# A graph network's prologue without its barrier: edges of the first superchunk alone, x in three lots on two queues, the own part's bias on TensorE

### What is the reference?

```python
h = relu(layernorm(x))
row = [src, self]; col = [dst, self]; ew = [1 ... 1, 2 ... 2]
reduced = segment_sum(h[col] * ew[:, None], row) / segment_sum(1, row)
x = x + relu(concatenate([reduced, h], 1) @ kernel + bias)
h = relu(layernorm(x))
q = h[src] @ Wq.T + bq; k = h[dst] @ Wk.T + bk; v = h[dst] @ Wv.T + bv     # 8 heads of 16
a = exp(clip(einsum(q, k) / 4, -10, 10))
out = segment_sum(a / (segment_sum(a, src)[src] + 1e-8) * v, src) + h
x = x + layernorm(out) * gamma + beta
```

### What was edited?

The first block and its barrier go. The edge arrays move from a tensor of their own into the later rows of the gather ring `got`, behind the rows that hold x at the start. The SyncE queue loads `src` and the first two of three lots of x; the ScalarE queue loads the weights, the last lot of x and `dst`. VectorE works up only the first 122 columns of the edges before the sorting of superchunk 0 (`bin_numbers(0, T)`, `payloads(0, T)`) and the other 1442 columns after its placing steps; the gather that first overwrites the edge arrays waits for that (`s_taken`). The normalisation's statistics are taken in three lots, with the square root of each on ScalarE, placed before, between and behind the first pairs. Four pairs are now beside the digits, and the placing steps carry pairs from number 11 on where they carried them from 7 on. The bias of the own part is added by TensorE, as a product of a row of ones with the bias row into the same bank, and the SyncE queue stores the own part. The zeroing of two DRAM buffers is issued behind the first base rows, and GpSimd's second set of constants waits for the first one-hots.

```diff
-    s_x = sem("s_x")
+    s_x = [sem(f"s_xin{i}") for i in range(3)]
...
-    with ExitStack() as phase:
-        src_i = sbp(phase, "src_i", [P, COLS], I32)
-        dst_e = sbp(phase, "dst_e", [P, COLS], I32)
...
-        with nc.Block() as block:
-            c_pool = Count(sem("s_const"))
...
-            @block.sync
-                sp.wait_ge(s_pad, 2)
...
-                sp.dma_start(xs0[:, 0:BINS - 1, :],
-                             x[0:head, :].rearrange("(n p) f -> p n f", p=P)).then_inc(s_x, 16)
-                sp.dma_start(xs0[0:LAST_NODES, BINS - 1, :], x[head:N_NODES, :]).then_inc(s_x, 16)
...
-                a.wait_ge(s_wl, 16 * 5)
...
-                v.wait_ge(s_edge, 64)
-                v.wait_ge(s_pad, 2)
-                c.inc(v.tensor_scalar(out=tmp_i[:, :], in0=src_i[:, :], scalar1=7, scalar2=None,
-                                      op0=ALU.arith_shift_right))
-                after(v, c)
-                c.inc(v.tensor_copy(bin_b[:, :], tmp_i[:, :]))
...
+    edges = got[:, :, :].rearrange("p a b -> p (a b)")[:, 2 * BINS * D:2 * BINS * D + 6 * COLS].bitcast(I32)\
+        .rearrange("p (k c) -> p k c", c=COLS)
+    src_i, dst_e, tmp_i = edges[:, 0, :], edges[:, 1, :], edges[:, 2, :]
+    FIRST_OVER_EDGES = 2 * BINS * D // ROW
...
+    x_lots = [(0, 16), (16, 32), (32, BINS)]
+    CONSTS = 13
...
-        NEXT = 4 + len(first_ranks)
+        beside = list(range(4 + len(first_ranks), 8 + len(first_ranks)))
+        NEXT = beside[-1] + 1
...
             @block.sync
             def _(sp):
+                sp.wait_ge(s_pad, 2)
+                sp.dma_start(src_i[:, 0:FULL], src[0:FULL * P].rearrange("(p c) -> p c", c=FULL)).then_inc(s_src, 16)
...
+                sp.wait_ge(s_pad, 3)
+                for i in range(2):
+                    n0, n1 = x_lots[i]
+                    sp.dma_start(xs0[:, n0:n1, :], x[n0 * P:n1 * P, :].rearrange("(n p) f -> p n f", p=P))\
+                      .then_inc(s_x[i], 16)
                 sp.wait_ge(s_zset, 1)
                 for i in range(2):
                     sp.dma_start(base_d[i, :, :, :].rearrange("l (g b) t -> (l g) (b t)", b=RB), zero_h)\
                       .then_inc(s_zero, 16)
-                for i in range(2):
-                    sp.dma_start(local_d[i, P * P:LOCAL].rearrange("(p c) -> p c", c=P), zeros[0:T, 0:P].bitcast(I32))\
-                      .then_inc(s_zero, 16)
-                slots_at = bins_d.rearrange("(r c) -> r c", c=P)
-                sp.dma_start(slots_at[BINS * CAPT:BINS * CAPT + P, :], zeros[:, 0:P].bitcast(I32)).then_inc(s_zero, 16)
-                sp.wait_ge(s_zero, 16 * 5)
+                sp.wait_ge(s_zero, 16 * 2)
...
                 base_rows(0)
+                for i in range(2):
+                    sp.dma_start(local_d[i, P * P:LOCAL].rearrange("(p c) -> p c", c=P), zeros[0:T, 0:P].bitcast(I32))\
+                      .then_inc(s_zero, 16)
+                slots_at = bins_d.rearrange("(r c) -> r c", c=P)
+                sp.dma_start(slots_at[BINS * CAPT:BINS * CAPT + P, :], zeros[:, 0:P].bitcast(I32)).then_inc(s_zero, 16)
+                for w in range(PAIRS):
+                    m = len(nodes(w))
+                    sp.wait_ge(s_oc, w + 1)
+                    sp.dma_start(own_view[:, 2 * w:2 * w + m, :], own_s[:, w % OWN, 0:m, :])\
+                      .then_inc(s_ownw[w % OWN], 16)
                 base_rows(1)
...
-                c = Count(sem("s_gc"))
-                iota = lambda t, **k: c.inc(g.iota(t, allow_small_or_imprecise_dtypes=True, **k))
+                c_pool = Count(s_const)
+                first = lambda t, **k: c_pool.inc(g.iota(t, allow_small_or_imprecise_dtypes=True, **k))
+                first(iota_b[:, :, :], pattern=[[1, BINS], [0, OB]], base=0, channel_multiplier=0)
...
+                g.memset(zeros, 0.0).then_inc(s_zset, 1)
+                c_pool.inc(g.memset(acc[:, :, D:W0], 1.0))
+                c_pool.inc(g.memset(one_row[:, :], 1.0))
+                first(iota_l[:, :], pattern=[[1, P]], base=0, channel_multiplier=0)
+                first(iota1[:, :], pattern=[[1, P]], base=1, channel_multiplier=0)
+                first(my_lane[:, :], pattern=[[1, 1]], base=-1, channel_multiplier=-1)
+                first(tcol_less[:, :], pattern=[[1, 1]], base=-1, channel_multiplier=1)
+                first(tcol[:, :], pattern=[[1, 1]], base=0, channel_multiplier=1)
+                assert c_pool.n == CONSTS
+                after(g, c_pool)
+                g.wait_ge(s_oh, 1)
+
+                c = c_pool
+                iota = first
...
-                def own_bias(u):
-                    m = len(nodes(u))
-                    g.wait_ge(s_oc, u + 1)
-                    g.tensor_tensor(out=own_s[:, u % OWN, 0:m, :], in0=own_s[:, u % OWN, 0:m, :],
-                                    in1=b0_b[:, :].unsqueeze(1).to_broadcast([P, m, D]), op=ALU.add).then_inc(s_ob, 1)
...
-                    own_bias(u)
                     split_low(u)
...
+                        if k == 0 and a <= FIRST_OVER_EDGES < b:
+                            g.wait_ge(s_taken, 1)
...
+                def bin_numbers(a, b):
+                    c.inc(v.tensor_scalar(out=tmp_i[:, a:b], in0=src_i[:, a:b], scalar1=7, scalar2=None,
+                                          op0=ALU.arith_shift_right))
+                    after(v, c)
+                    c.inc(v.tensor_copy(bin_b[:, a:b], tmp_i[:, a:b]))
+                    c.inc(v.tensor_scalar(out=src_i[:, a:b], in0=src_i[:, a:b], scalar1=P - 1, scalar2=None,
+                                          op0=ALU.bitwise_and))
+                    after(v, c)
+
+                def payloads(a, b):
+                    c.inc(v.tensor_scalar(out=tmp_i[:, a:b], in0=dst_e[:, a:b], scalar1=10, scalar2=None,
+                                          op0=ALU.arith_shift_right))
+                    c.inc(v.tensor_scalar(out=src_i[:, a:b], in0=src_i[:, a:b], scalar1=8.0, scalar2=8.0,
+                                          op0=ALU.mult, op1=ALU.add))
+                    c.inc(v.tensor_scalar(out=dst_e[:, a:b], in0=dst_e[:, a:b], scalar1=1023, scalar2=None,
+                                          op0=ALU.bitwise_and))
+                    after(v, c)
+                    c.inc(v.tensor_tensor(out=pcs[:, 1, a:b], in0=src_i[:, a:b], in1=tmp_i[:, a:b], op=ALU.add))
+                    c.inc(v.tensor_copy(pcs[:, 0, a:b], dst_e[:, a:b]))
+                    after(v, c)
...
+                def digits(k, beside=()):
                     m = tiles_of(k)
                     v.wait_ge(s_rankr, RANK_GROUPS * (k + 1))
                     c.inc(v.tensor_reduce(out=pos[:, 0:m], in_=posg[:, :, 0:m].rearrange("p g t -> p t g"),
                                           axis=AX.X, op=ALU.max))
+                    for u in beside[0:2]:
+                        pair(u)
                     after(v, c)
...
+                    for u in beside[2:3]:
+                        pair(u)
...
+                    for u in beside[3:4]:
+                        pair(u)
...
+                def normalise(i):
+                    n0, n1 = x_lots[i]
+                    v.wait_ge(s_x[i], 32 if n1 == BINS else 16)
...
+                def scale(i):
+                    n0, n1 = x_lots[i]
+                    v.wait_ge(s_root0, i + 1)
+                    c.inc(v.reciprocal(out=rstd[:, n0:n1], in_=rstd[:, n0:n1]))
...
+                v.wait_ge(s_src, 32)
+                v.wait_ge(s_pad, 2)
+                bin_numbers(0, T)
+                v.wait_ge(s_const, 1)
                 bins_one_hot(0)
+                v.wait_ge(s_const, CONSTS)
+                normalise(0)
+                scale(0)
                 block_counts(0)
-                scale()
                 bases(0)
-                for u in range(4):
-                    pair(u)
+                normalise(1)
+                scale(1)
+                pair(3)
+                normalise(2)
+                scale(2)
                 v.wait_ge(s_more, 1)
                 for u, lot in first_ranks:
                     ranks(0, lot)
                     pair(u)
-                digits(0)
+                    if u == 4:
+                        v.wait_ge(s_edge, 32)
+                        payloads(0, T)
+                digits(0, beside)
...
+                bin_numbers(T, COLS)
                 bins_one_hot(1)
                 rows_of_slots(0)
                 cut_rows(0)
+                payloads(T, COLS)
+                v.sem_inc(s_taken, 1)
                 block_counts(1)
                 bases(1)
                 bins_one_hot(2)
...
-                            ins = t.matmul(bank[6][:, 2 * i * D:2 * (i + 1) * D], hT[:, (u - 1) % 2, i, :],
-                                           k0_s[:, :, :].rearrange("p a f -> p (a f)"), start=True, stop=True)
+                            t.matmul(bank[6][:, 2 * i * D:2 * (i + 1) * D], hT[:, (u - 1) % 2, i, :],
```

(150 more changed lines are left out.)

### What does the profiler show before the change?

The page is one execution under the profiler, slowest core; times in us unless marked ns, Lnnn a source line. Parts: engine busy times, 40 slices in busy tenths (PEclk is TensorE's granted clock), DMA queues, the critical chain, the costliest instruction groups (busy, mean ns, idle before and its releaser), DMA issues. The chain is left out here.

```text
span 4504.0 us, 77412 instructions
## 1 busy us (share of the span) xinstructions
PE 2526.6 (56%) x19172; PEld 2133.5 (47%) x19172; DVE 3082.9 (68%) x8516; ACT 2055.9 (46%) x5988; POOL 3312.1 (74%) x3364
## 2 busy tenths in 40 slices
PE   5655555545545555544355666666666666666662
PEld 3444444434444444433334555555555555555551
DVE  7766666666667666655376777777777777777777
ACT  4343553543553543644544444444444444444442
POOL 4777777777777777777747777777777777777774
PEclk9666666666657666666566556566566655656665
DMA  3333433433433332433434444454444444444444
GB/s 97 105 85 86 103 91 83 103 93 80 103 96 77 103 96 75 104 98 96 94 113 117 132 132 133 132 134 130 134 131 133 132 133 132 132 131 134 132 131 59
DMA packets 258609, 496.15 MB, mean 110 GB/s; under 512 B 73651, under 2 KB 168363, under 8 KB 258188
## 3 DMA queue, kind: packets, MB, share of 16 engines
q0 software_dynamic: 153968, 371.50, 31.6%
q1 hardware_dynamic: 96700, 116.10, 9.5%
q10 hardware_dynamic: 7520, 3.61, 0.3%
HBM read 471.43 MB, written 59.32 MB: 118 GB/s over the span
## 5 line engine op out<-in xcount | busy, mean ns | idle before, releaser
L550 POOL DMA_INDIRECT got<-hk_table,dst x1563 | 1630.6, 1043 | 503.6 <-issue 462.5
L1502 POOL DMA_INDIRECT kv<-kv_table,dst_i x1611 | 1523.2, 946 | 491.6 <-issue 490.2
L1022 PE MATMUL bank<-got,oh 128*128 x2187 | 596.0, 282 | 962.9 <-issue 405.3
L782 DVE TENSOR_TENSOR acc<-acc,bank 128x129 f32 x2187 | 635.3, 290 | 661.3 <-PE bank L1024 220.1
L1653 PE MATMUL bank<-q,ohT 128*128 x4833 | 560.9, 293 | 766.5 <-DVE prod L1522 717.4
L1653 PEld LDWEIGHTS bank<-q,ohT 128*128 128x128 bf16 x4833 | 442.1, 132 | 908.1 <-issue 565.0
L1663 PE MATMUL bank<-wv_s,oh_f 128*128 128x136 f32 x3222 | 814.7, 418 | 9.2 <-DVE wv_s L1543 9.2
L1022 PEld LDWEIGHTS bank<-got,oh 128*128 128x128 bf16 x2187 | 280.7, 128 | 1080.8 <-issue 898.6
L1663 PEld LDWEIGHTS bank<-wv_s,oh_f 128*128 128x128 f32 x3222 | 708.1, 307 | 10.3 <-DVE wv_s L1543 10.2
L1119 ACT ACTIVATE away<-iota,negx 128x128 bf16<-128x128 f32 x2187 | 707.3, 386 | 0.0
L1125 ACT ACTIVATE oh<-away 128x384 bf16<-128x384 bf16 x733 | 383.2, 523 | 594.1 <-PE bank L1024 562.3
(11 more groups left out here) (216 smaller groups left out, 3234.2 us busy)
## 6 DMA issues: line engine op xcount, KB each, us to landing
lane_r<-lane_of_slot SPq DMA_DIRECT2D x269, 192.0 KB, 3.3
slots_by_bin<-sorted_chunk SPq DMA_DIRECT2D x637, 61.0 KB
kv<-kv_table,dst_i POOLq DMA_INDIRECT x1611
got<-hk_table,dst POOLq DMA_INDIRECT x1563
kv_table<-qkv SPq DMA_DIRECT2D x12, 512.0 KB, 2.9
hk_table<-hk POOLq DMA_DIRECT2D x6, 772.0 KB, 5.4
own_part<-oh ACTq DMA_DIRECT2D x24, 128.0 KB, 1.8
out<-o SPq DMA_DIRECT2D x12, 256.0 KB
```

The costliest lines, as they stand in the source:

```text
L550: g.indirect_dma_start(out=got[:, (tile0[k] + t) % RING0, :], out_offset=None, in_=hk_d, in_offset=bass.IndirectOffsetOnAxis(dst0[:, k % 2 ...
L782: v.tensor_tensor(out=o, in0=o, in1=total0(u)[:, i * W0:(i + 1) * W0], op=ALU.add)\
L1022: t.matmul(o, w, low, start=True, stop=False)
L1502: g.indirect_dma_start(out=kv[:, r, i, :], out_offset=None, in_=kv_d, in_offset=bass.IndirectOffsetOnAxis(dst_i[:, t:t + 1], 0))\
```

### How fast was the old version?

| | before |
|---|---|
| median of 3 runs | 4501.15 us |
| the profiled execution, its time | 4506.02 us |
| its span in the profile | 4504.0 us |
| GpSimd busy | 3312.1 us (74%) |
| VectorE busy | 3082.9 us (68%) |
| TensorE matmul busy | 2526.6 us (56%) |
| ScalarE busy | 2055.9 us (46%) |
| mean granted TensorE clock | 0.628 |

### What was expected?

GpSimd issue bounds the gather stage, so prologue gains count whole: -12 - 4 - 5 + 2.5 = -18.5 us, first gather near 120 us. Forecast 4483 us, 8 times in 10 between 4474 and 4493.

### What happened to the run time?

The kernel needs nearly the same time, 0.21% more.

The kernel is slower: 4512.08 us (median of 36 runs) against 4502.81 us (37 runs) of the kernel before, measured on the same chips; the ratio is 1.0021 with a 95% interval of 1.0016 to 1.0027, so 7 to 12 us are lost. The profiled execution spans 4513.3 us.

A forecast was written before the change was run, and what follows sets the result against it.

The forecast's parts named there:

- the price of the bias product: Placing steps: TensorE pays about half of the 1.03 us product more per pair; early pairs lengthen, with no number given.
- its 12 us: Prologue: of the 18 us before the barrier falls, 12 us counted as kept at the start of the digits.
- start of the digits: Prologue without the barrier: digits start at about 52 us instead of 64.34 us, a gain of 12 us.
- digits to first value product (four pairs beside them): Digits stage: four node pairs beside the digits add some 2.5 us to VectorE.
- first to 16th value product: Fifteen placing steps: each 0.25 us shorter, 4 us in sum.
- 16th to last value product: Last six placing steps: most pair work gone, 0.8 us less each, 5 us in sum.
- first gather (the sum): End of the prologue: terms sum to -18.5 us, first gather near 120 us instead of 138.91 us.
- The gather stage takes whatever the prologue gains: Stage after the prologue: GpSimd issue-bound, about 1.34 us a gather, so each microsecond gained at the first gather reaches the end.
- VectorE limits the placing steps: Placing steps: VectorE is the limit; GpSimd's 1.44 us bias add, lying over the 1.41 us value product, goes; TensorE's loop next.
- The strongest way to slower: TensorE's pair loop limits: 0.5 us more in 25 pairs, twice that in seven cold, late x; 4512 us; slower 0.03.

### Why was the prediction wrong?

The main cause of the measured outcome is the bias product over a single row of TensorE's array. Done alone in the kernel before, it made it slower by 0.40% (first gather at 158.1 instead of 138.9 us). Taken out of the changed kernel, with the bias back on GpSimd, it left a kernel that is 0.26% faster than before (first gather at 121.2 us). With 128 rows in place of one the whole change is 0.67% faster (113.8 us). The weight loads on either side of the one-row product have to wait, 0.65 and 0.23 us each time, and TensorE's products stay at their long durations until 97 us. Waits put around a 128-row product did the same and a little more (long durations until 95.8 us, first gather at 155.5 us, in one run).

The step that failed is the price of the bias product. For the placing steps the prediction put TensorE's extra work at about half of the 1.03 us product for each pair; for the early pairs it said that the new products lengthen them, inside its 12 us and with no number. Measured, an early pair grew by 1.75 us (3.16 to 4.91 us). At the short durations the table and bias products of a pair took 2.12 us (106.47 to 108.59 us) where the table products alone took 1.03 us: 1.09 us more, twice the estimate. With the bias product over 128 rows they took 1.55 us (75.36 to 76.91 us), 0.52 us more. So half was right for a product whose weight loads are hidden, and these were not.

The sum, term by term. Each stretch is taken from the digits' start and the starts of VectorE's value products; minus is a gain against the kernel before:

| | forecast | after | 128 rows |
|---|---|---|---|
| start of the digits | -12 us | +1.3 us | -13.3 us |
| digits to first value product (four pairs beside them) | +2.5 us | +8.7 us | +2.3 us |
| first to 16th value product | -4 us | +7.2 us | -7.7 us |
| 16th to last value product | -5 us | -5.9 us | -5.2 us |
| last value product to first gather | | -1.3 us | -1.3 us |
| first gather (the sum) | -18.5 us | +9.9 us | -25.1 us |

The largest miss is the first row. With the bias product over 128 rows every term came out near its forecast or better, and the kernel took 4476.38 us, inside the range that was given for this one. The plan for the barrier, the edges and the pairs was sound; one term spoiled it.

Point by point:

- *The gather stage takes whatever the prologue gains, because GpSimd's issue bounds it.* Right. From first to last gather the seven kernels that were run (before, after and five variants) took 2124.7 to 2132.9 us, while the first gather moved between 109.3 and 158.1 us. The time followed the first gather within about 4 us: the changed kernel lost 9.9 us there and about 9 us in time.
- *The digits begin 12 us earlier.* Wrong as it stands: 65.64 instead of 64.34 us. With the bias on GpSimd they begin at 48.10 us, 16.2 us earlier, so the part on barrier, edges and lots was right and even too careful. x came in time (VectorE waited 0.96 us for the first lot), `src` was there at 7.88 us. What ate the gain was the early pairs, 1.75 us each: the ranks are interleaved with them, and VectorE waited 3.3 to 4.1 us for the ranks behind each.
- *TensorE pays about half of the 1.03 us product more for each pair.* The mis-sized term, as said above. The estimate counted columns at the short durations. It left out that each of a pair's two bias products breaks the run of weight loads, and that TensorE was at its lower level, where one of them takes 0.79 us and not 0.48 us.
- *VectorE limits the placing steps, and 0.25 us goes with GpSimd's add.* Wrong for this kernel, where VectorE waited 0.62 us in each step for the placing products of TensorE. At the short durations a step took 3.24 us, on average as before (3.21 us, from three steps of 3.07 us and one of 3.64 us). The loss lies in the second and third step, still at the long durations: the first three steps took 14.1 us instead of 6.1 us. Nor was the value product the operation that GpSimd's add lengthened: it stayed at 1.41 us. `rest` was, 0.95 to 0.41 us. With no bias on either engine, or with the product over 128 rows, a step took about 2.54 us, 0.67 us less than the 3.21 us: the gain was there, and larger than forecast.
- *Four pairs beside the digits cost VectorE 2.5 us.* In the changed kernel they cost more, because they were TensorE's: from the start of the digits to the first placing product on TensorE it took 23.5 us (9.8 us before) with one row and 12.4 us with 128.
- *The last six placing steps lose most of their pair work and gain 5 us.* Right: 5.9 us. The last bias product starts at 133.2 us, before them.
- *The strongest way to slower: the pair loop through TensorE becomes the limit; 4512 us.* The mechanism is what happened. That the time agrees is luck: the sum had 0.5 us more a pair, 1 us in cold ones, and lots of x that come late, and the pairs paid up to 1.75 us while the lots were not late. It was given a chance of 3%. The trace of the kernel before had its condition: TensorE's table product in the early pairs already waited for ScalarE in a loop of 3.16 us through one bank, so anything added to that loop was on the path. What was missing is the price of a product that follows one over another number of rows.

The Trainium skill, "TensorE: Matmul & The Clock Gate", the table of "Why this matters for your kernels", says that a single product over 32 rows takes the same time as one over 128. The traces agree, down to one row, where the weight loads wait in both cases: 0.79 us with one row, 0.80 us with 128. What the single row cost is not its own time but the waits of the loads around it. Its Part 3 ("The mechanism") states that weight loads overlap running products only when their row groups differ; in the 128-row run they overlapped (a load at 22.61 us under a product of 22.05 to 23.24 us) though both take all rows, and with one row they did not. The measurement decides. Its Part 1 says that TensorE runs at 1.2 GHz unless it has been busy; the durations until 97 us agree with the lower level, though the busy column shows 10.00 of 10 us there, so that column does not tell when TensorE counts as busy.

### What carries over to other kernels?

A product that adds a bias should span as many rows as the products around it: repeat the bias row in all partitions and multiply by 1/128, and the weight loads stay hidden. When work is moved to TensorE, price it in the loop that waits for it, at the durations which TensorE has at that place, and look at the idle time of its weight loads and not at its busy share. Where several parts of a change are meant to add up, run them apart: here one line turned a gain of 25.1 us at the first gather (with 128 rows) into a loss of 9.9 us.

### What did the runs show of the hardware?

- A one-row f32 product of 128 columns between 128-row products: 0.65 us idle before its weight load and 0.23 us before the next one at the long durations, none with 128 rows. Over the run 24.9 us in 49 gaps before the bias products' loads against none.
- The gap goes with a change in the number of rows: in the kernel before, the ranks alternate products over 128 and 26 rows, and each weight load waits 0.42 us at the long durations and 0.22 us at the short ones.
- By itself a one-row product is as long as one over 128 rows: 0.79 us against 0.80 us at the long durations, 0.48 against 0.49 us at the short ones, the 128-row one with waits around it.
- With the gaps around the bias products TensorE kept its long durations for 75 us (21.7 to 97 us), with a matmul busy time of 10.00 us in a stretch of 10 us; with the waits until 95.8 us; without gaps the first short durations came at 33.7 us. Since the ranks have such gaps in every kernel, and TensorE reached the short durations among them, the size of a gap is not the whole rule, and what is stays open.
- The granted clock column reads 1.00 from the start of a trace until the first recorded fall, whatever the durations are. With the bias on GpSimd four table products took 2.05 and then 1.10 us under 1.00, 2.04 us under 0.50 and 1.03 us under the next 1.00. In the changed kernel no fall is recorded before 138 us.
- GpSimd's f32 add over VectorE's f32 `rest` makes it 0.95 instead of 0.41 us. The f16 value product is 1.41 us where GpSimd's subtraction lies over its start (no bias at all) and 0.95 us where it does not (128-row bias, 77.14 us).
